# Slots of an expert layer from one eight-maximum per tile, joined expert weights, and GpSimd drains between indirect transfers

## The edit

For each block of eight tiles the ranks now carry the expert number as a fraction (a third matmul adds expert/256) and 32768 on the experts that a token picked (the diagonal of the triangular mask). One eight-maximum a tile then finds all eight slots and experts of each token, where 64 masked sums of eight tiles did before. All eight tiles' places are released at once, not four at a time. The maxima come in the order of the keys, so the weights are put in that order by a compare, a product and a sum, behind the release. Gate and down weights lie side by side in one tensor, one copy stages both, and there are four staging buffers, not eight. GpSimd drains after each indirect transfer of the second half's scatters and of the first half's gathers.

```diff
-STAGED = 8
+STAGED = 4
-CHUNK = 4
+PICKED = 32768.0
+LATER_SLOTS = float(P * (EXPERTS - 1))
+PER_EXPERT = 256.0
...
+            nc.gpsimd.affine_select(out=earlier[:], in_=earlier[:], compare_op=ALU.not_equal, fill=PICKED, base=0,
+                                    pattern=[[1, P]], channel_multiplier=-1).then_inc(made, 1)
             for t in range(TILES):
-                pool.wait_ge(placed, t // CHUNK + 1)
+                pool.wait_ge(placed, t // TPB + 1)
                 for k in range(TOPK):
                     nc.gpsimd.indirect_dma_start(G.slots_in[t // TPH], ...
+                    if t >= TPH:
+                        pool.drain()
...
                 for k in range(TOPK):
                     nc.gpsimd.indirect_dma_start(got[:, t % RING, k, :], None, G.slots_out[t // TPH], ...
+                    if t < TPH:
+                        pool.drain()
...
-                    last = nc.tensor.matmul(to[:, t, 0:EXPERTS], ones_bf[:], before[:, w * TPB + t, :], start=False, stop=True)
+                    nc.tensor.matmul(to[:, t, 0:EXPERTS], ones_bf[:], before[:, w * TPB + t, :], start=False, stop=False)
+                    last = nc.tensor.matmul(to[:, t, 0:EXPERTS], ones_bf[0:1, :], share[:], start=False, stop=True)
...
-                for t0 in range(0, TPB, CHUNK):
-                    ix = index[:, w * TPB + t0:w * TPB + t0 + CHUNK, :]
-                    for t in range(CHUNK):
-                        for k in range(TOPK):
-                            nc.vector.scalar_tensor_tensor(junk[:, k, :], column[:], ix[:, t, k:k + 1], rank[:, t0 + t, :],
-                                                           ALU.is_equal, ALU.mult, accum_out=slot[:, t, k:k + 1])
-                        nc.vector.drain()
+                for t in range(TPB):
+                    nc.vector.max(keys[:, t, :], probs[:, w, t, :])
+                nc.vector.drain()
...
+            def order_weights(h, w):
+                t0 = h * TPH + w * TPB
+                by_score = index[:, w * TPB:(w + 1) * TPB, :].unsqueeze(2).to_broadcast([P, TPB, TOPK, TOPK])
+                weights = w8[:, t0:t0 + TPB, :]
+                nc.vector.tensor_tensor(same[:], expert_i[:].unsqueeze(3).to_broadcast([P, TPB, TOPK, TOPK]), by_score, ALU.is_equal)
+                nc.vector.drain()
+                nc.vector.tensor_tensor(same[:], same[:], weights.unsqueeze(2).to_broadcast([P, TPB, TOPK, TOPK]), ALU.mult)
+                nc.vector.drain()
+                nc.vector.reduce_sum(weights, same[:], AX.X)
+                nc.vector.drain()
...
                 for w in range(2):
                     find_places(h, w)
                     if w == 0:
                         write_owners(h)
+                    order_weights(h, w)
                 add_shared(h)
...
                 for j in range(GROUP):
-                    part = slice(INTER * (j % 2), INTER * (j % 2 + 1))
-                    nc.vector.tensor_copy(up_w[:, d % STAGED, j, :], wg[:].rearrange("p e i -> p (e i)")[:, bass.ds(e[j] * INTER, INTER)])
-                    last = nc.vector.tensor_copy(down_w[part, d % STAGED, j // 2, :],
-                                                 wd[part, :, :].rearrange("p e d -> p (e d)")[:, bass.ds(e[j] * DM, DM)])
+                    last = nc.vector.tensor_copy(staged_w[:, d % STAGED, j, :],
+                                                 wgd[:].rearrange("p e i -> p (e i)")[:, bass.ds(e[j] * (INTER + DM), INTER + DM)])
```

More of the change, by code:

```diff
@@ L822, in moe @@
         tile_expert = m.sbuf("tile_expert", [1, HALVES, DYN_TILES], I32)
-        wg = m.sbuf("wg", [P, EXPERTS, INTER])
-        wd = m.sbuf("wd", [P, EXPERTS, DM])
+        wgd = m.sbuf("wgd", [P, EXPERTS, INTER + DM])
         xn = m.sbuf("xn", [P, TILES, DM])
@@ L845, in moe @@
             ends = r.sbuf("ends", [P, 2, EXPERTS])
-            junk = r.sbuf("junk", [P, TOPK, EXPERTS], BF16)
+            share = r.sbuf("share", [1, EXPERTS], BF16)
             owner = r.sbuf("owner", [P, 1])
-            slot = r.sbuf("slot", [P, CHUNK, TOPK])
-            slot_i, low = r.sbuf("slot_i", [P, CHUNK, TOPK], I32), r.sbuf("low", [P, CHUNK, TOPK], I32)
+            keys = r.sbuf("keys", [P, TPB, TOPK])
+            key_i, expert_i, slot_i, low = (r.sbuf(n, [P, TPB, TOPK], I32) for n in ("key_i", "expert_i", "slot_i", "low"))
+            same = r.sbuf("same", [P, TPB, TOPK, TOPK])
             hs = r.sbuf("hs", [INTER, HALF])
@@ L855, in moe @@
             xT = e.sbuf("xT", [P, 2, HALF])
-            up_w = e.sbuf("up_w", [P, STAGED, GROUP, INTER])
-            down_w = e.sbuf("down_w", [P, STAGED, GROUP // 2, DM])
+            staged_w = e.sbuf("staged_w", [P, STAGED, GROUP, INTER + DM])
             hT = e.sbuf("hT", [P, 2, GROUP // 2, P])
@@ L871, in moe @@
             "router_landed", "shared_landed", "wg_landed", "wd_landed"))
-        made, xn_ready, turned, xnT_ready, logits_done, logits_taken, probs_ready, picked_ready, counted, plan_ready = (m.sem(n) for n in (
-            "made", "xn_ready", "turned", "xnT_ready", "logits_done", "logits_taken", "probs_ready", "picked_ready", "counted",
+        made, share_ready, xn_ready, turned, xnT_ready, logits_done, logits_taken, probs_ready, picked_ready, counted, plan_ready = (m.sem(n) for n in (
+            "made", "share_ready", "xn_ready", "turned", "xnT_ready", "logits_done", "logits_taken", "probs_ready", "picked_ready", "counted",
             "plan_ready"))
@@ L891, in _ @@
             sp.dma_start(wds[:], W["w_down_sharedT"]).then_inc(shared_landed, 16)
-            sp.dma_start(wg[:], W["w_gateT"]).then_inc(wg_landed, 16)
+            sp.dma_start(wgd[:, :, 0:INTER], W["w_gateT"]).then_inc(wg_landed, 16)
             for i in range(2):
-                sp.dma_start(wd[i * INTER:(i + 1) * INTER, :, :], W["w_downT"]).then_inc(wd_landed, 16)
+                sp.dma_start(wgd[i * INTER:(i + 1) * INTER, :, INTER:], W["w_downT"]).then_inc(wd_landed, 16)
             sp.wait_ge(router_landed, 32)
@@ L930, in _ @@
                                     pattern=[[1, P]], channel_multiplier=-1).then_inc(made, 1)
+            pool.wait_ge(made, 2)
+            nc.gpsimd.affine_select(out=earlier[:], in_=earlier[:], compare_op=ALU.not_equal, fill=PICKED, base=0,
+                                    pattern=[[1, P]], channel_multiplier=-1).then_inc(made, 1)
             for t in range(TILES):
-                pool.wait_ge(placed, t // CHUNK + 1)
+                pool.wait_ge(placed, t // TPB + 1)
                 for k in range(TOPK):
@@ L973, in ranks @@
             def ranks(h, w):
+                pe.wait_ge(share_ready, 1)
                 to = ps_lo[:].rearrange("p a (b e) -> p (a b) e", b=2)
@@ L999, in shared @@
                     last.then_inc(shared_done, 1)
-            pe.wait_ge(made, 2)
+            pe.wait_ge(made, 3)
             pe.wait_ge(router_landed, 32)
@@ L1032, in up @@
                 for j in range(GROUP):
-                    w = up_w[:, d % STAGED, j, :] if d is not None else wg[:, GROUP * g + j, :]
+                    w = (staged_w[:, d % STAGED, j, :] if d is not None else wgd[:, GROUP * g + j, :])[:, 0:INTER]
                     last = nc.tensor.matmul(psH[INTER * (j % 2):INTER * (j % 2 + 1), n % 2, (j // 2) * P:(j // 2 + 1) * P], w,
@@ L1043, in down @@
                     part = slice(INTER * (j % 2), INTER * (j % 2 + 1))
-                    w = down_w[part, d % STAGED, j // 2, :] if d is not None else wd[part, GROUP * g + j, :]
+                    w = (staged_w[part, d % STAGED, j, :] if d is not None else wgd[part, GROUP * g + j, :])[:, INTER:]
                     last = nc.tensor.matmul(psY[:, n % 2, j % 2, (j // 2) * DM:(j // 2 + 1) * DM], hT[part, n % 2, j // 2, :], w,
@@ L1179, in plan @@
                 nc.vector.drain()
-                nc.vector.tensor_tensor(delta[:], delta[:], column[:], ALU.subtract)
+                nc.vector.tensor_scalar(delta[:], delta[:], float(P), None, ALU.mult)
                 nc.vector.tensor_scalar(owner[:], owner[:], float(EXPERTS - 1), None, ALU.min).then_inc(owner_ready, 1)
-                nc.vector.drain()
-                nc.vector.tensor_scalar(delta[:], delta[:], float(P), float(P * (EXPERTS - 1)), ALU.mult, ALU.add)
                 nc.vector.drain()
@@ L1187, in find_places @@
                 dve.wait_ge(ranked, 2 * h + w + 1)
-                over, rank = logits[:, w, :, :], probs[:, w, :, :]
+                over, key = logits[:, w, :, :], probs[:, w, :, :]
                 within = ps_lo[:].rearrange("p a (b e) -> p (a b) e", b=2)[:, :, 0:EXPERTS]
-                nc.vector.scalar_tensor_tensor(over, within, float(P), delta[:].unsqueeze(1).to_broadcast([P, TPB, EXPERTS]),
+                nc.vector.scalar_tensor_tensor(over, within, PICKED + P, delta[:].unsqueeze(1).to_broadcast([P, TPB, EXPERTS]),
@@ L1191, in find_places @@
                                                ALU.is_ge, ALU.mult)
                 nc.vector.drain()
```

(45 more changed lines are left out.)

## The program it belongs to

```python
logits = x @ router_w.T + expert_bias[None, :]          # 160 experts
probs = sigmoid(logits)
top_w, top_idx = top_k(probs, 8)
top_w = top_w / (sum(top_w) + 1e-09) * 2.5
combine = zeros((T, 160)).at[arange(T)[:, None], top_idx].set(top_w)
h1 = silu(einsum('th,eih->eti', x, w_gate))             # 128 -> 64
routed = einsum('eti,ehi->th', h1 * combine.T[:, :, None], w_down)
shared = silu(x @ w_gate_shared.T) @ w_down_shared.T
return routed + shared
```

## Baseline

| quantity | before |
|---|---|
| time, median of three runs | 3648.58 us |
| time of the profiled execution | 3661.74 us |
| its span | 3660.5 us |
| busy: TensorE / VectorE / GpSimd / ScalarE | 1948.7 / 1785.5 / 1281.6 / 1111.3 us |
| GpSimd scatters of layers n and m, 256 each | 248.8 and 246.7 us busy |
| mean granted TensorE clock | 0.746 of full speed |

### Its profile

How to read it: one execution, slowest core, us unless ns; L and a number is a source line. 1 busy time by engine, 2 the same in 40 slices (tenths; PEclk the granted TensorE clock), 3 DMA queues, 4 the chain that set the end, 5 groups by cost and what they waited for, 6 DMA issues and landing times. The chain is left out here.

```text
span 3660.5 us, 45609 instructions
## 1 busy us (share of the span) xinstructions
PE 1948.7 (53%) x13711; PEld 1191.7 (33%) x13711; DVE 1785.5 (49%) x5251; ACT 1111.3 (30%) x2082; POOL 1281.6 (35%) x1306
## 2 busy tenths in 40 slices
PE   6888988542020287566006989899302116846700
PEld 3454554431010155344003444443201004634500
DVE  6565665787154222233347767675723613223322
ACT  0334434320000065334002656556100005723500
POOL 0131221242736602443740111111175462054376
PEclk9988989775555598777556989899655558967855
DMA  7400000007101166455215111110711015745622
GB/s 269 202 1 0 0 0 0 10 10 182 52 23 44 56 224 217 142 161 177 52 37 147 28 30 40 29 41 2 181 51 35 32 44 194 254 128 164 191 58 66
DMA packets 151156, 326.97 MB, mean 89 GB/s; under 512 B 30947, under 2 KB 40547, under 8 KB 145555
## 3 DMA queue, kind: packets, MB, share of 16 engines
q1 hardware_dynamic: 118166, 257.12, 22.4%
q0 software_dynamic: 32768, 67.17, 6.3%
HBM read 166.40 MB, written 157.38 MB: 88 GB/s over the span
## 5 line engine op out<-in xcount | busy, mean ns | idle before, releaser
L1712 DVE TENSOR_REDUCE b_peak<-b_psM 128x1 f32<-128x512 f32 (+3 forms) x768 | 377.1, 548 | 118.4 <-PE b_psM L1575 87.3
L1693 ACT ACTIVATE b_pT<-b_psE 128x512 f32<-128x512 f32 (+3 forms) x768 | 323.8, 494 | 244.0 <-PE b_psE L1588 241.6
L945 POOL DMA_INDIRECT n_xn<-slots_out,n_place x256 | 247.3, 966 | 343.7 <-DMA slots_out<-n_y 179.0
L945 POOL DMA_INDIRECT m_xn<-slots_out,m_place x256 | 244.5, 955 | 351.3 <-DMA slots_out<-m_y 174.9
L935 POOL DMA_INDIRECT slots_in<-n_xn,n_place x256 | 248.8, 972 | 223.8 <-DVE n_place L1212 141.5
L935 POOL DMA_INDIRECT slots_in<-m_xn,m_place x256 | 246.7, 964 | 224.0 <-DVE m_place L1212 141.6
L1546 POOL TENSOR_SCALAR_AFFINE_SELECT b_pT<-b_pT 128x512 f32<-128x512 f32 x128 | 81.4, 636 | 447.8 <-ACT b_pT L1693 447.8
L1570 PE MATMUL b_psM<-b_kS,b_qS 72*128 72x512 bf16 (+3 forms) x640 | 210.8, 344 | 36.2 <-DMA b_kS<-k_parts 21.8
L1588 PE MATMUL b_psE<-b_qS,b_kS 75*128 75x512 bf16 (+3 forms) x768 | 207.1, 338 | 20.5 <-issue 11.4
L1259 DVE COPY m_up_w<-m_wg 128x64 f32 x256 | 50.0, 195 | 286.1 <-PE m_psY L1045 181.9
L1259 DVE COPY n_up_w<-n_wg 128x64 f32 x256 | 50.2, 196 | 279.4 <-PE n_psY L1045 179.0
(11 more groups left out here) (346 smaller groups left out, 4834.0 us busy)
## 6 DMA issues: line engine op xcount, KB each, us to landing
slots_in<-a_zeros SPq DMA_DIRECT2D x36, 1024.0 KB
m_rows<-slots_in SPq DMA_DIRECT2D x144, 256.0 KB
slots_out<-m_y SPq DMA_DIRECT2D x144, 256.0 KB
n_rows<-slots_in SPq DMA_DIRECT2D x144, 256.0 KB
slots_out<-n_y SPq DMA_DIRECT2D x144, 256.0 KB
m_wd<-in_w_downT SPq DMA_DIRECT2D x2, 5120.0 KB
n_wd<-in_w_downT SPq DMA_DIRECT2D x2, 5120.0 KB
b_qS<-q_parts SPq DMA_DIRECT2D x48, 192.0 KB
```

The source lines that it names most:

```text
L945: nc.gpsimd.indirect_dma_start(got[:, t % RING, k, :], None, G.slots_out[t // TPH], bass.IndirectOffsetOnAxis(place[:, t, k:k + 1], 0)).th ...
L1693: nc.scalar.activation(pT[:, e % KEPT, h, q0:HALF], psE[:, j % BANKS, q0:HALF], ACT.Exp, scale=SCALE).then_inc(e_taken, 1)
L1712: nc.vector.reduce_max(to, psM[:, bank, 0:size], AX.X).then_inc(m_taken, 1)
```

## Forecast, written ahead of the run

The bound was an order, not one engine: half 0's experts start only when VectorE has planned both halves. Earlier starts and shorter half 1 experts save 210 us a layer, twice, giving 3230 us, range 3110 to 3370.

## On the chip

Change in run time: +14.3%.

The changed kernel takes 4176.29 us (median of ten runs, 4170.51 to 4186.09) where the kernel before takes 3655.27 us (ten runs): a ratio of 1.1427, with a 95% interval of 1.1408 to 1.1446. It is 521 us slower.

A forecast was written before the change was run, and what follows sets the result against it.

The forecast's parts named there:

- The price of a drain: GpSimd drains behind half 1's scatters: estimated 0.3 to 0.8 us each, ending those scatters between 3005 and 3070 us.
- The opposite case that the forecast named: GpSimd drains wait for transfers to land, 2 to 3 us each on 256 a layer: about 4000 us; chance 0.05.
- The drains as a relief for the other engines: Expert stages: drains free engines that stood still beside gathers, so half 1 takes about 230 us for 282.
- Half 1's experts in about 230 us: Second half's expert stage: starts about 3040 us in place of 3198 and takes about 230 us for 282.
- Half 1's planning beside half 0's scatters: VectorE's 80 us routing and 40 to 50 us of planning fit beside half 0's 163 us of scatters.
- An earlier start of half 0's experts: Second expert layer: half 0's experts start near 2825 us in place of 3030.
- The tail of 170 us: End of each layer: stays 170 us, so the second layer ends near 3440 us in place of 3650.

## Afterwards

### Why the prediction was wrong

The forecast was 3230 us, faster; the kernel takes 4176. The main cause is the drains that GpSimd makes after each scatter of the second half (half 1) and after each gather of the first (half 0): with them taken out and all else kept the changed kernel takes 3609 us, and the drains alone, put into the kernel before, bring it from 3656 to 4214 us. Both ways they cost about 560 us.

- *The price of a drain* is the step that failed. The forecast put it at 0.3 to 0.8 us from no row of the trace. Undisturbed it measured 1.74 us (a gap of 2.04 us between transfers for 0.30). On average it was 2.1 us behind a scatter and 2.3 us behind a gather (transfers 3.38 and 3.61 us apart, undrained ones 1.27), and 2.7 us beside half 0's experts (50 scatters, 3.97 us apart). Half 1's scatters took 432 us where 201 to 265 were expected. The opposite case that the forecast named, a drain as long as a landing, some 2 to 3 us, had the size right; it was given a chance of 0.05 and 4000 us. Whether the drain does wait for the landing stays open. In the trace of the changed kernel a transfer of 64 KB takes 2.2 us from issue to landing. The Trainium skill, page "DMA: Bandwidth & Descriptors", section "Anatomy of one DMA — SWDGE (gpsimd) path", gives a transfer that GpSimd issues about 2.0 us of fixed cost and the bytes at 436 GB/s, by which 64 KB would be an estimated 2.15 us; the trace agrees. The trace of before has no landing of an indirect transfer, but SyncE's transfers of 32 KB took 2.6 to 2.8 us from issue to landing there, a row from which a drain as long as a landing could have been priced.

- *The drains as a relief for the other engines*, on which the forecast rested its faster experts, held beside the scatters. Beside drained scatters half 0's experts did their work between 3131 and 3300 us, in under 170 us. Without drains the same experts took 284 us, 128 of them beside scatters with 56 matmuls done. But with a drain behind each transfer GpSimd became the slowest chain: TensorE, VectorE and ScalarE stood idle for 232 us until half 1's scatters were over.

- *Half 1's experts in about 230 us* was wrong for the same cause. They were spread over some 400 us (3532 to 3933), since VectorE copies weights and adds gathered rows in one order, and the rows came 3.61 us a transfer; with the drains of the gathers alone taken out they took 279 us.

- *Half 1's planning beside half 0's scatters* was estimated too short. Half 0's experts, which come behind it, were to start 185 us after the layer's first scatter; they started 246 us after it, and GpSimd waited 52 us for half 1's places. Beside the 163 us of undrained scatters VectorE was busy for only 28 us. The forecast had itself noted that VectorE stands still beside scatters, and still let this work fit there. The cheaper way to find the slots did cut VectorE's busy time, from 1785.5 to 1571.8 us, but that time was not what set the pace.

- *An earlier start of half 0's experts*, 205 us expected, is worth little without drains. With all drains taken out they were free to start 257 us after the layer's first scatter, where it was 381 us before: 124 us sooner. But they ran only once the undrained scatters were over, 128 us later; half 1's experts took 279 us, as the 282 before. So without drains the kernel gained 1.3% (interval 1.0 to 1.7), not the 11.5% that was forecast.

- *The tail of 170 us* held: its gathers are undrained before and after.

The two wishes, a short GpSimd chain and engines that move beside it, can be had together to a good part: with one drain behind each eighth transfer the kernel took 3450 us, 5.7% less than before. Half 1's scatters then took 199 us, 36 more than undrained ones and not 269 more: an eighth as many drains at about the same price each.

This run also shows that the drain's price was not the only error. One drain for eight transfers left half 1's scatters as short as the forecast had them, and still 3450 us lie 80 us above its range. In the second layer half 0's experts started 60 us later than forecast (245 us after the first scatter for 185), took 240 us for 215, and half 1's took 263 for 230: some 120 us a layer, about what separates 3450 from 3230 us over two layers.

### What to carry to other kernels

Before putting drains into a chain of transfers, count them, reckon each at about one time from issue to landing (here 2.1 to 2.3 us on average against 2.2), and look whether that chain then ends last; a drain behind one transfer cost about what a drain behind eight did. Where engines stand still beside a stream of GpSimd's indirect transfers, try a pause every few transfers: one every eighth let 855 matmuls through in 199 us, where an undrained stream let 56 through in 128. An earlier start of a stage is worth little while what runs beside it keeps the stage from moving.

### What the runs showed of the hardware

Undrained indirect transfers, 1.27 us apart, held up engines that share no data with them: ScalarE took a TensorE result 20.6 us after it was done, and its starts came 11.2 or 22.4 us apart. With a pause behind each transfer, of 2.04 us at its shortest by a drain or 1.53 us by a plain wait for the landing, or one of 2.34 us behind each eighth, the experts moved. What is held up, the signals or something ahead of them, is not shown by these runs.

The profile's record of an indirect transfer, 0.97 us, is not its duration: it lands 2.2 us after issue when nothing else moves and 3.1 us (median) beside the experts' loads and stores. The Trainium skill, page "Perfetto Trace Analysis", section "DMA Instruction — SWDGE (GPSIMD)", says that such a record ends with the writing of descriptors, not with the data; the two numbers agree with it.
